# Second attention layer: edge weights summed into a node-by-node matrix together with the edge counts, then a dense product

**Trace summary.** The page is one execution under the profiler, slowest core; times in us unless marked ns, Lnnn a source line. Parts: engine busy times, 40 slices in busy tenths (PEclk is TensorE's granted clock), DMA queues, the critical chain, the costliest instruction groups (busy, mean ns, idle before and its releaser), DMA issues. The chain is left out here.

```text
span 4465.2 us, 77594 instructions
## 1 busy us (share of the span) xinstructions
PE 3856.0 (86%) x19211; PEld 2693.7 (60%) x19212; DVE 2665.7 (60%) x8361; ACT 1812.1 (41%) x4859; POOL 1490.9 (33%) x1504
## 2 busy tenths in 40 slices
PE   6979998399993979995888789676889995999999
PEld 4657775255542667774555544344886775878787
DVE  4479999688886369997888882004995114011100
ACT  0057776188872012222666651015993100111111
POOL 0156664277770157774777610000000000001110
PEclk9989999599996989997999989888999995999999
DMA  3278886188882279996888701620000003716252
GB/s 113 77 237 292 290 295 205 54 296 292 294 271 74 74 247 322 317 323 220 288 293 293 236 0 43 237 95 0 0 0 25 25 1 149 290 44 237 47 190 70
DMA packets 199834, 765.42 MB, mean 171 GB/s; under 512 B 32526, under 2 KB 55934, under 8 KB 199630
## 3 DMA queue, kind: packets, MB, share of 16 engines
q0 software_dynamic: 118688, 566.12, 38.4%
q1 hardware_dynamic: 77998, 194.43, 12.3%
q10 hardware_dynamic: 3072, 3.94, 0.3%
HBM read 838.05 MB, written 26.48 MB: 194 GB/s over the span
## 5 line engine op out<-in xcount | busy, mean ns | idle before, releaser
L689 PE MATMUL l_psZ<-X,ident 128*128 128x396 f32 (+3 forms) x2656 | 807.8, 426 | 0.9 <-DMA X<-fs,near_src 0.8
L890 POOL DMA_INDIRECT a_g<-fs,pair_src x664 | 704.8, 1061 | 240.4 <-issue 104.8
L625 POOL DMA_INDIRECT X<-fs,near_src x664 | 628.0, 946 | 338.9 <-DVE l_zr L657 181.3
L966 PE MATMUL a_psO<-a_g,a_sel 128*128 128x396 f32 (+1 forms) x1992 | 705.6, 500 | 14.1 <-DVE a_g L914 11.5
L689 PEld LDWEIGHTS l_psZ<-X,ident 128*128 128x128 f32 x2656 | 496.9, 190 | 187.8 <-DMA X<-fs,near_src 2.1
L945 ACT ACTIVATE a_g<-a_g,L 128x99 f32<-128x99 f32 (+1 forms) x1494 | 529.8, 428 | 156.1 <-DMA a_g<-fs,pair_src 153.6
L966 PEld LDWEIGHTS a_psO<-a_g,a_sel 128*128 128x128 f32 x1992 | 362.6, 191 | 282.0 <-issue 74.6
L686 PE MATMUL l_psZ<-fd,l_spread 128*128 x1328 | 450.4, 420 | 47.7 <-ACT l_spread L602 47.6
L922 DVE TENSOR_TENSOR acc<-acc,a_psO 128x386 f32 (+2 forms) x664 | 343.3, 559 | 100.2 <-PE a_psO L966 94.9
L2333 PEld LDWEIGHTS r_psH<-r_rowsT,ew_w 128*128 128x128 f32 x2916 | 332.1, 193 | 8.4 <-issue 1.5
L2333 PE MATMUL r_psH<-r_rowsT,ew_w 128*128 128x128 f32 x2916 | 332.4, 276 | 1.1 <-DVE r_rowsT L2291 1.1
(11 more groups left out here) (427 smaller groups left out, 5441.9 us busy)
## 6 DMA issues: line engine op xcount, KB each, us to landing
ew_w<-in_L_ffn_w SPq DMA_DIRECT2D x54, 3456.0 KB
l_dsts<-near_rows SPq DMA_DIRECT2D x166, 128.0 KB
hw_w<-in_L_ffn_w SPq DMA_DIRECT2D x8, 2304.0 KB
disp<-in_L_ffn_w SPq DMA_DIRECT2D x8, 2304.0 KB
X<-fs,near_src POOLq DMA_INDIRECT x664, 4.9
a_g<-fs,pair_src POOLq DMA_INDIRECT x664, 4.6
H<-in_L_ffn_b SPq DMA_DIRECT2D x27, 384.0 KB, 3.5
X<-in_x SPq DMA_DIRECT2D x2, 3456.0 KB, 21.1
```

The lines of the kernel that those rows point to most:

```text
L625: nc.gpsimd.indirect_dma_start(out=g[:, n % RING, :], out_offset=None, in_=fs, in_offset=bass.IndirectOffsetOnAxis(ap=R.near_src[:, n:n + ...
L689: last = nc.tensor.matmul(psZ[k][:, a, 0:hi - lo], R.ident[:], g[:, j, lo:hi], start=False, stop=True, skip_group_check=True)
L890: nc.gpsimd.indirect_dma_start(out=g[:, n % RING, 0:width], out_offset=None, in_=table, in_offset=bass.IndirectOffsetOnAxis(ap=R.pair_src[ ...
L966: last = nc.tensor.matmul(psO[j][:, a, 0:hi - lo], sel[:, j, k, :].bitcast(F32), g[:, j * 2 + k, lo:hi], start=(k == 0), stop=(k == 1))
```

**Starting point.**

- median of 3 runs: 4468.2 us (4468.08 to 4470.5)
- the profiled execution's own time: 4466.89 us
- its span: 4465.2 us
- TensorE busy: 3856.0 us, 86% of the span
- VectorE busy: 2665.7 us, 60%
- ScalarE busy: 1812.1 us, 41%
- GpSimd busy: 1490.9 us, 33%
- TensorE's mean granted clock, of full speed: 0.936

**Computes.**

```python
def gatv2(x, src, dst, Ws, bs, Wd, bd, attn):     # twice: 8 heads, then 1 head
    ...
    alpha = ex / denom[dst]
    out = jax.ops.segment_sum(alpha[:, :, None] * fs[src], dst, num_segments=N)
    return jax.nn.elu(out)

def gcn_conv(x, W, b, src, dst, n_nodes):         # twice, with self-loops added to src, dst
    h = x @ W
    deg = segment_sum(ones_like(dst), dst)
    dinv = where(deg > 0, rsqrt(deg), 0.0)
    norm = dinv[src] * dinv[dst]
    out = segment_sum(h[src] * norm[:, None], dst)
    return out + b

x = x + gnn0(layernorm(x))      # the two gatv2 layers
x = x + soft_moe(layernorm(x))
x = x + gnn1(layernorm(x))      # the two gcn_conv layers
x = x + moe(layernorm(x))
```

**Patch.** The second layer no longer gathers rows of `fs` for each edge. `edge_sums` makes two 1280 x 1280 matrices by source and destination in one pass over the edges: the softmax weights summed (float32, in SBUF) and the edge counts (16-bit integers). It takes 118 visits of 512 edges and 32 destinations. For each visit one of four source masks is made by ScalarE, one or two by VectorE, and two or one are fetched by GpSimd as rows of an identity matrix that the first layer's softmax stage writes to DRAM. The moving operand has 96 columns: the weights' high parts, their low parts and the plain selection, all in float16. `mix_rows` then multiplies the summed weights by the 1280 rows of `fs`, held in SBUF, in 200 float32 products, while the counts are stored to DRAM; they come back during `soft_combine`. The clearing of both matrices moves to the second layer's softmax stage, the norm's statistics to `soft_combine`, and `edge_counts` goes. The set-up makes the source lists for the fetches, and the edge lists now stay in SBUF through the attention layers.

```diff
-WIDE = 8
+WIDE, NARROW = 4, P // 4
 WIDE_GROUPS = -(-EDGES // (P * WIDE))
-WIDE_VISITS = WIDE_GROUPS + NB - 1
+WIDE_BLOCKS = -(-NODES // NARROW)
+WIDE_VISITS = WIDE_GROUPS + WIDE_BLOCKS - 1
+FETCHED = 2
...
+            for k in range(FETCHED):
+                last = nc.vector.tensor_scalar(wide_tile[:, k, :], wide_u, float(WIDE), float(WIDE - FETCHED + k), ALU.mult, ALU.add)
+            chain(last)
+            for q in range(4):
+                last = nc.vector.tensor_scalar(wide_hot[:, q], wide_tile[0:TQ], tile_nof[:, q:q + 1], None, ALU.is_equal)
+            last.then_inc(s_hot, 1)
...
+            pe.wait_ge(s_hot, 3)
+            for k in range(FETCHED):
+                for q in range(4):
+                    nc.tensor.matmul(fetched[k], rowsf[:, 0, q, :], wide_hot[:, q, k, :], start=(q == 0), stop=(q == 3))
...
-def edge_softmax(nc, R, name, heads):
+def edge_softmax(nc, R, name, heads, summed):
...
+        if not summed:
+            @block.sync
+            def _(sp):
+                sp.wait_ge(s_strip, 2)
+                for b in range(NB):
+                    sp.dma_start(R.eye[b * P:(b + 1) * P, :], strip[:, (NB - 1 - b) * P:(NB - 1 - b) * P + ROWS]).then_inc(s_eye, 16)
+                sp.wait_ge(s_eye, 16 * NB)
...
+                    if summed:
+                        lo, hi = 0, TILES
+                        pe.wait_ge(s_turns, q + 1)
+                    else:
+                        lo, hi = (0, 2 * PAIR_VISITS) if q == 0 else (max(0, q * VQ - NEAR_BLOCKS), min(2 * PAIR_VISITS, q * VQ + VQ + 2 * NB))
+                    last = nc.tensor.matmul(back[:, lo:hi], S[:, q, h, 1:P + 1], turn[:, q, lo:hi], start=(q == 0), stop=(q == 3), skip_group_check=True)
...
+            if summed:
+                for b in range(NB):
+                    nc.scalar.activation(R.sums[:, b].rearrange("p (c i) -> p c i", c=NB), bcast(R.ident[:], 1, NB), ACT.Copy, scale=0.0).then_inc(s_empty, 1)
...
+                nc.gpsimd.iota(numbers[:], [[1, TILES]], 0, 0, allow_small_or_imprecise_dtypes=True).then_inc(s_numbers, 1)
+                nc.gpsimd.memset(R.counts[:], 0).then_inc(s_blank, 1)
+                pool.wait_ge(s_blank, 1)
+                for b in range(NB):
+                    nc.gpsimd.tensor_copy(R.counts[:, b, b * P:(b + 1) * P], R.ident[:]).then_inc(s_empty, 1)
+            else:
+                nc.gpsimd.memset(strip[:], 0.0).then_inc(s_strip, 1)
+                pool.wait_ge(s_strip, 1)
+                nc.gpsimd.tensor_copy(strip[:, ROWS - P:ROWS], R.ident[:]).then_inc(s_strip, 1)
...
+            if summed:
+                dve.wait_ge(s_numbers, 1)
+                for q in range(4):
+                    nc.vector.tensor_scalar(turn[:, q], numbers[0:VQ, :], R.near_tile[:, q:q + 1], None, ALU.is_equal).then_inc(s_turns, 1)
...
+def edge_sums(nc, R, name, table, rows, x):
+    UP = 2.0 ** 15
+    FETCHES = 4
+    BATCH = NB // 2
+    fetches = (2, 1)
+    with Scope(nc, name) as c:
+        nodes, one = c.sb("nodes", [P, ROWS], F16), c.sb("one", [P, 1])
+        srcf, minus = c.sb("src", [P, TILES]), c.sb("minus", [P, TILES])
+        weight = c.sb("weight", [P, TILES, 2], F16)
+        away = c.sb("away", [P, ROWS], F16)
+        pick = [c.sb(f"pick{s}", [P, WIDE - fetches[s], ROWS], F16) for s in range(2)]
+        fetched = [c.sb(f"fetched{f}", [P, fetches[f % 2], ROWS], F16) for f in range(FETCHES)]
+        sel = c.sb("sel", [P, 2, WIDE, 3, NARROW], F16)
+        psC = [c.ps(f"psC{s}", [P, 2, BANK]) for s in range(2)]
+        s_v, s_nodes, s_cast, s_minus, s_away, s_eq, s_sel, s_pick, s_mm = (
+            c.sem(n) for n in ("v", "nodes", "cast", "minus", "away", "eq", "sel", "pick", "mm"))
+        s_part, s_add, s_rows, s_x = c.sem("part"), c.sem("add"), c.sem("rows"), c.sem("x")
+        s_fetched = [c.sem(f"fetched{f}") for f in range(FETCHES)]
+        block = c.enter_context(nc.Block())
+        def loop(eng, one):
+            with eng.Fori(0, WIDE_VISITS // 2) as i:
+                for s in range(2):
+                    one(i, s)
+        assert WIDE_VISITS % 2 == 0
+        @block.sync
+        def _(sp):
+            sp.dma_start(rows, table.rearrange("(b p) d -> p b d", p=P)).then_inc(s_rows, 16)
+            sp.dma_start(R.X[:, 0:LENT, :], x[0:LENT * P, :].rearrange("(b p) d -> p b d", p=P)).then_inc(s_x, 16)
+            sp.wait_ge(s_rows, 16)
+            sp.wait_ge(s_x, 16)
+        @block.gpsimd
+        def _(pool):
+            nc.gpsimd.iota(nodes[:], [[1, ROWS]], 0, 0, allow_small_or_imprecise_dtypes=True).then_inc(s_nodes, 1)
+            for v in range(WIDE_VISITS):
+                if v >= FETCHES:
+                    pool.wait_ge(s_mm, v - FETCHES + 1 + 2)
+                for k in range(fetches[v % 2]):
+                    nc.gpsimd.indirect_dma_start(
+                        out=fetched[v % FETCHES][:, k, :], out_offset=None, in_=R.eye,
+                        in_offset=bass.IndirectOffsetOnAxis(ap=R.wide_src[:, FETCHED - fetches[v % 2] + k, v:v + 1], axis=0)).then_inc(s_fetched[v % FETCHES], 16)
+        @block.scalar
+        def _(act):
+            act.wait_ge(s_cast, 1)
+            nc.scalar.mul(minus[:], srcf[:], -1.0).then_inc(s_minus, 1)
+            act.wait_ge(s_minus, 1)
+            def make(i, s):
+                v = i * 2 + s
+                grp = act.value_load(R.wide_group[0:1, ds(v, 1)], min_val=0, max_val=WIDE_GROUPS - 1)
+                act.wait_ge(s_pick, v + 1)
+                nc.scalar.activation(away[:], nodes[:], ACT.Abs, bias=minus[:, ds(grp * WIDE, 1)]).then_inc(s_away, 1)
+                act.wait_ge(s_mm, v + 1)
+                act.wait_ge(s_away, v + 1)
+                nc.scalar.activation(pick[s][:, 0, :], away[:], ACT.Relu, scale=-1.0, bias=one[:]).then_inc(s_pick, 1)
+            act.sem_inc(s_pick, 1)
+            loop(act, make)
+        @block.vector
+        def _(dve):
+            chain = Chain(dve, s_v)
+            chain(nc.vector.memset(one[:], 1.0))
+            chain(nc.vector.tensor_copy(srcf[:], R.src[:]))
+            dve.wait_ge(s_nodes, 1)
+            dve.sem_inc(s_cast, 1)
+            w = R.L[:, 0, 0:TILES]
+            high, low = weight[:, :, 0], weight[:, :, 1]
+            chain(nc.vector.tensor_scalar(high, w, UP, None, ALU.mult))
+            chain(nc.vector.scalar_tensor_tensor(out=low, in0=w, scalar=UP, in1=high, op0=ALU.mult, op1=ALU.subtract))
+            dve.sem_inc(s_mm, 2)
+            dve.sem_inc(s_add, 2)
+            def make(i, s):
+                v = i * 2 + s
+                grp = dve.value_load(R.wide_group[0:1, ds(v, 1)], min_val=0, max_val=WIDE_GROUPS - 1)
+                blk_ = dve.value_load(R.wide_block[0:1, ds(v, 1)], min_val=0, max_val=WIDE_BLOCKS - 1)
+                dve.wait_ge(s_mm, v + 1)
+                own = sel[:, s, :, 2, :]
+                nc.vector.tensor_tensor(own, bcast(nodes[:, ds(blk_ * NARROW, NARROW)], 1, WIDE), bcast(R.dst[:, ds(grp * WIDE, WIDE)], 2, NARROW), ALU.is_equal).then_inc(s_eq, 1)
+                for k in range(1, WIDE - fetches[s]):
+                    nc.vector.tensor_scalar(pick[s][:, k, :], nodes[:], srcf[:, ds(grp * WIDE + k, 1)], None, ALU.is_equal)
+                dve.wait_ge(s_eq, v + 1)
+                nc.vector.tensor_tensor(sel[:, s, :, 0:2, :], bcast(own, 2, 2), bcast(weight[:, ds(grp * WIDE, WIDE), :], 3, NARROW), ALU.mult).then_inc(s_sel, 1)
+            def add(i, s):
+                v = i * 2 + s
+                blk_ = dve.value_load(R.wide_block[0:1, ds(v, 1)], min_val=0, max_val=WIDE_BLOCKS - 1)
+                sums, counts = (t[:, :, ds(blk_ * NARROW, NARROW)].rearrange("p (a b) q -> p a b q", a=2) for t in (R.sums, R.counts))
+                high, low, edges = (psC[s][:, :, 0:BATCH * 3 * NARROW].rearrange("p a (b k q) -> p a b k q", b=BATCH, k=3)[:, :, :, k, :] for k in range(3))
+                dve.wait_ge(s_mm, v + 3)
+                dve.wait_ge(s_add, v + 2)
+                nc.vector.tensor_tensor(sums, sums, low, ALU.add).then_inc(s_part, 1)
+                nc.vector.tensor_tensor(counts, counts, edges, ALU.add)
+                dve.wait_ge(s_part, v + 1)
+                nc.vector.tensor_tensor(sums, sums, high, ALU.add).then_inc(s_add, 1)
+            make(0, 0)
+            whole = WIDE_VISITS // 2 - 1
+            with dve.Fori(0, whole) as i:
+                make(i, 1)
+                add(i, 0)
+                make(i + 1, 0)
+                add(i, 1)
+            make(whole, 1)
+            add(whole, 0)
+            add(whole, 1)
+            dve.wait_ge(s_add, WIDE_VISITS + 2)
+        @block.tensor
+        def _(pe):
+            def multiply(i, f):
+                v, s = i * FETCHES + f, f % 2
+                n = fetches[s]
+                pe.wait_ge(s_add, v + 1)
+                pe.wait_ge(s_sel, v + 1)
+                pe.wait_ge(s_pick, v + 2)
+                pe.wait_ge(s_fetched[f], i * 16 * n + 16 * n)
+                for b in range(NB):
```

(106 more changed lines are left out.)

192 lines of the change are left out of this document (43 added, 149 removed).

**Predicted.** Two serial stages, aggregation (gathers, scaling, matmuls) and edge counts (ScalarE slowest), give way to visits with VectorE longest: 378 + 12 + 105 + 10 - 465 - 280 - 15 = -255 us, so 4213 us, between 4140 and 4310.

**Outcome.** The edit saved 3.2% of the run time.

| | before | after |
|---|---|---|
| median | 4467.95 us (4466.68 to 4470.5, 8 runs) | 4324.38 us (4321.28 to 4330.05, 8 runs) |
| ratio | | 0.9679, 95% interval 0.9668 to 0.9689 |
| span of the profiled execution | 4465.2 us | 4321.8 us |

The change makes the kernel 143.6 us faster, between a half and two thirds of the 255 us forecast, and the time lies 14 us above the range. From the page of the kernel after: the span and the busy times.

The account below looks back on a forecast made before the run.

Parts of the forecast that it names:

- the set-up and the softmax: Extra selections in the set-up and the attention softmax, forecast to cost some 10 us.
- the first part: Removal of the edge-counting stage with entry and exit, about 280 us, and of the norm's clearing and statistics, about 15 us.
- the dense product with its end: Second layer's summed weights times source rows: 200 matmuls at 0.49 us, 98 us, and about 7 us at its borders.
- The other terms: Among them: old aggregation removed, 465 us; counting stage, 280; norm work, 15; and 12 us added for entry to the visits.
- the price of a visit: Each of 118 second-layer visits was taken at 3.2 us, 378 us in all; VectorE was listed longest at 3.0 us.
- all clearings: Clearings, with stores and loads, were expected to hide behind other work.
- The gathers stayed off the path: In each visit, GpSimd's 1.5 gathers at 1.05 us were expected to fit under TensorE's 2.8 us of products.
- the loads and stores: Stores and loads were expected to hide, like the clearings.
- The rival that the forecast named: Gather descriptors, VectorE's masks and chained additions hold each other up: 5.5 us per visit, 4485 us; slower given 0.04.

**Why the change gained 144 us and not the 255 forecast.**

**The main cause of the gain.** The stage that counted the edges stood alone on the path. With that stage alone left out, the old kernel took 4183.6 us for 4464.2 us in one execution each, 280.6 us less. The changed kernel gives up this stage and 18 us around the norm, 298.7 us in all between the aggregated rows and the convolutions. What took the place of the gathered aggregation gives part of that back: from the softmax weights to the aggregated rows the new kernel needs 594.3 us for 468.3 us (+126.0), and the set-up and the softmax grew by 26.0 us. So all of the gain comes from the counting stage and the norm; summing the weights into a matrix and multiplying took longer here than the gathers did. The forecast had 295 us for the first part, and that step held. VectorE's addition of the counts costs nothing where it now rides along: without it the kernel took 4327.3 us (one execution) for 4324.4 us.

**Where the 111 us between forecast and result lie.** The visits took 74.5 us more than forecast, the dense product with its end 26.6 us, the set-up and the softmax 16.0 us. The other terms together were off by 5.7 us the other way.

**The step that failed most: the price of a visit.** The forecast listed the engines' busy times for each of the 118 visits (VectorE 3.0 us, ScalarE 2.7, TensorE 2.8), took 3.2 us for the longest with some waiting, and left out the words that VectorE's queue loads. The visits took 3.83 us, 452.5 us in all with 378 forecast. For each visit the queue loads three words at 0.30 us with address arithmetic. Two of them, ahead of the next selection, come late: the second addition of the sums waits for the result of the first, and the queue reaches the loads only when that wait is over. From the first addition's end to the next selection the trace has 1.6 to 2.0 us, of which only the second addition and part of the counts' is work. With VectorE's addresses fixed, so that its queue loads nothing, and every instruction of the engines kept, the kernel took 4220.9 us. With two loads per visit issued behind the masks, the loop written out, and all work done, it took 4220.2 us; what the new place, the smaller number and the missing loop each gave was not tried apart. Both put the visit at 2.94 us, which is ScalarE's two passes of 1.36 us with about 0.1 us behind each. So the loads with their addresses, where they stood, added 0.9 us to what the engines need. That 3.2 us lies near these 2.94 us is in part luck: the forecast took VectorE for the longest, and with the loads out of the way it is ScalarE, busy for 276.8 us of 300 with 258.2 us of VectorE.

The Trainium skill, "Perfetto Trace Analysis", section "Sequencer Loop", says that a sequencer pushes engine instructions into a queue and executes control instructions itself. The trace agrees: the loads have rows of their own on VectorE's queue, 0.30 us each, and idle time of the engine beside them.

The old counting stage had the same loads and hid them: there VectorE's mean idle time ahead of a selection was 0.21 us (10.3 us in 49 visits), behind an addition of 1.48 us. Each visit had twice the edges, and one long addition with no wait for a part of itself ahead of the loads. The change made the visits more and shorter, so that a fixed cost per visit came out. Which of the two differences weighs more was not tried.

**What looked like the cause and was not.** In the stage of the visits TensorE waited 152 us for VectorE's selections, VectorE 57 us, by the profile, for TensorE's products, and the granted clock was 0.84 of full speed. With half of the products left out the clock stood at 0.50 (1.2 GHz) through the stage and the kernel took 4324.5 us (one execution), as with all of them. In that run 121.6 us of the gaps ahead of the selections bear TensorE's name, for 57 us with all products, and the gaps are as long (123.9 us for 125.8). In both runs the selection starts 0.20 us behind the queue's last register instruction ahead of the wait, in every visit from the fourth on: the name tells which semaphore came last, not what the queue was doing. The waits for products that were real stood ahead of the first additions, 16.1 us in the whole stage with all products and 3.9 us with half of them.

**The dense product: right in kind, wrong in size.** The dense product of the summed weights with the source rows was forecast at 200 products of 0.49 us, 98 us; they took 129.9 us. The step that failed is the price of one product. The mean of one matmul record, 487 ns, is a length that overlaps the next one's, and a float32 product leaves two records here (400 for 200 products). In the old kernel the row of the soft mixture's combining stage, which also multiplies in float32, showed both: 320 records for 160 products and 106.2 us busy, which is 0.66 us per product, 133 us for 200.

**The set-up and the softmax: 26 us with about 10 forecast.** The forecast let all clearings hide behind other work, and one did not. GpSimd clears the counts in the second layer's softmax, and one of VectorE's instructions that needs 0.22 us elsewhere stood for 9.63 us until the clearing ended at 2072.00 us. Timeline of VectorE, kernel after:

```profile
2062.12 0.29 DVE L850 TENSOR_TENSOR s_run<-ends 83x127 f32<-83x127 f32 x1
2062.44 9.63 DVE L851 TENSOR_SCALAR s_run<-s_run 83x127 f32<-83x127 f32 x1
2072.11 0.32 DVE L852 COPY s_pen<-s_run 83x127 f32<-83x127 f32 x1
```

Timeline of GpSimd in the same stretch:

```profile
2061.23 10.77 POOL L820 MEMSET counts<- 128x12800 uint16 x1
```

That is most of the 12.8 us by which the softmax grew. ScalarE's clearing of the sums, ten passes at the same time, delayed nothing: its next arithmetic instruction waited another 20.4 us for VectorE. The Trainium skill, "SBUF — State Buffer", section "SBUF: two separate sides", says that VectorE, in its two-port modes, and GpSimd share a pair of ports that is held for a whole instruction, so that the later one blocks. The trace fits: the comparison at 2062.12 us passed in 0.29 us during the clearing, and the multiplication behind it stood. No run here takes the clearing away, so this rests on the one place in the trace.

In the set-up, the load of the last quarter of each edge list, now 75 rows in place of 72, was issued in 4.30 and 5.97 us with 0.46 and 0.41 us before, and TensorE's first product moved from 6.87 to 13.28 us. Why it issues more slowly was not tried. About 4 us more are the products for the fetch lists. The set-up with the first layer grew by 13.2 us; the other 3 us lie behind the set-up and were not followed.

**What was right.** From the aggregated rows to the convolutions the kernel gained 298.7 us with 295 forecast. The gathers stayed off the path, as forecast (GpSimd waited 235 us for TensorE, TensorE once, 10.6 us, for fetched rows), and so did the loads and stores (the first reader of the aggregated rows starts 2.2 us behind the start of the last dense product). Behind the convolutions' start it changed by 3.2 us. The rival that the forecast named, gathers, masks and chained additions holding each other up for 5.5 us a visit, did not come: the masks took 0.57 us on the mean with 0.55 us before. Only its chained additions had a part in what happened, as the wait that kept the loads back.

**What to carry to other kernels.**

Where a loop of short instructions takes its addresses from memory, count the loads of the engine's own queue as a term of the visit: here 0.9 us of 3.8. Look for the wait in front of them: here the queue did not run past it, while two loads per visit behind the issue of the masks cost no time. Price float32 matmuls by busy time over products, not by the mean of a record. And when one engine's idle time carries another engine's name, take away that engine's work before believing it.

**What the runs showed of the hardware that was not expected.**

- TensorE with half of its products was granted the lower clock, 1.2 GHz, through the whole stage (0.50 of full speed on 2150 to 2450 us; 0.84 with all of them), at no cost in time, as it was not what the stage waited for. With VectorE's addresses fixed, and TensorE busy for 190 us of 300, the same stretch was granted 1.00, 2.4 GHz:

```profile
2150.00:2450.00 300.00, 189.88 (x4058) 175.23 (x4056) 258.15 (x661) 276.79 (x205) 145.48 (x153) 1.00 0.60 167
```

- Beside a GpSimd clearing of 12,800 16-bit elements per partition, 10.77 us, one of VectorE's instructions stood for 9.63 us and ended 0.07 us behind it, while another passed in 0.29 us.
- From the end of VectorE's first addition to its next selection passed 1.98 us with another 0.48 us addition in between and 1.98 us without it: the loads behind the wait for the first addition were as late in both.
